# Projections of the first pair of the second attention made inside the experts' spreading stage

### What is the reference?

```python
# end of the layer 0 experts: o is spread back with the same weights that gathered it
out_tok = jnp.einsum('beo,bke->bkeo', o, vals).reshape(b, K * E, d)
out = jnp.zeros_like(x).at[jnp.arange(b)[:, None], flat_idx].add(out_tok)
...
x = x + _layernorm(_L0_ffn_ref(_layernorm(x, axis=-1), ...), axis=-1)
# layer 1 attention of _layernorm(x): 8 heads over 2 groups of keys and values, latent size 32
q = (x @ wq).reshape(Bq, Tq, N_KV, N_REP, HEAD_DIM)
k_lat = (x @ wk_down).reshape(Bq, Tq, N_KV, D_LAT)
v_lat = (x @ wv_down).reshape(Bq, Tq, N_KV, D_LAT)
k = jnp.einsum('bkhl,ld->bkhd', k_lat, wk_up)
v = jnp.einsum('bkhl,ld->bkhd', v_lat, wv_up)
scores = jnp.einsum('bqhrd,bkhd->bhrqk', q, k) * scale
...
probs = jax.nn.softmax(scores, axis=-1)
y = jnp.einsum('bhrqk,bkhd->bqhrd', probs, v)
y = y.reshape(Bq, Tq, N_HEADS * HEAD_DIM)
return y @ wo
```

### Which lines change?

`phase_ffn0` now also projects pair 0. In its last loop TensorE transposes the rows of pair n and then, for n from 2 to 6, makes one of the five projections (k_0, q_0, k_1, q_1, v) of pair 0 into the spreading's bank n - 2. VectorE copies them out: two before its work on the last pair, three behind it. Their places in SBUF are in arrays that live through both phases and that hold the experts' biases earlier. The turn "first" of attention 1 is gone, and the waits of its turns are counted without it. Apart from that, the weight products before the spreading are sorted: 8 of `wqT` with `wkuT`, then 8 of `wvuT` with `wo`, where they took turns before.

```diff
 E0, HID0, TOP0 = 32, 512, 8
 
 
+def first_pair_places(g):
+
+    q = g["at1_qk"][:, 0].rearrange("p a (v n) -> p a v n", v=KV1)
+    k = g["at1_qk"][:, 1].rearrange("p a (b n) -> p a b n", b=2)
+    return q, k, g["at1_val"][:, 0:2 * 4 * KV1 * LAT1].rearrange("p (a n) -> p a n", a=2)
+
+
 STEPS0, SLOTS0, SLOTS0_UP = E0 // 4, 5, 6
 GROUP0 = 32
 QUADS, PAIRS = B // 4, B // 2
...
         gate_b = g["cho"].at["gate_b"]
         w1 = ph.sb("w1", [128, SLOTS0_UP, 4, HID0])
         w2 = ph.sb("w2", [128, SLOTS0, 4, 4, C])
-        w1b = ph.sb("w1b", [128, STEPS0, HID0])
-        w2b = ph.sb("w2b", [128, STEPS0, C])
+        w1b = g["at1_qk"][:].rearrange("p a b n -> p (a b n)").rearrange("p (s n) -> p s n", s=STEPS0)
+        w2b = g["at1_val"][:].rearrange("p (s n) -> p s n", s=STEPS0)
+        first_q, first_k, first_val = first_pair_places(g)
         stats = ph.sb("stats", [128, NT, 6])
         mv = ph.sb("mv", [128, NT, 2])
         var = ph.sb("var", [128, NT])
...
                 last.then_inc(w_ready, 1)
                 of_outputs(0)
                 of_outputs(1)
+                def copy_projection(i):
+
+                    dve.wait_ge(pair_full, i + 1)
+                    name = FIRST_PAIR[i]
+                    if name == "v":
+                        nc.vector.tensor_copy(first_val[:, 0], spread_bank(i)[:, 0:256]).then_inc(pair_copied, 1)
+                    elif name[0] == "q":
+                        nc.vector.tensor_copy(first_q[:, 0, int(name[-1])], spread_bank(i)).then_inc(pair_copied, 1)
+                    else:
+                        nc.vector.tensor_copy(first_k[:, 0, int(name[-1])], spread_bank(i)).then_inc(pair_copied, 1)
+
                 for n in range(PAIRS):
                     if n + 2 < PAIRS:
                         of_outputs(n + 2)
                     add(n)
+                    if n == 0:
+                        dve.wait_ge(s_bias, STEPS0)
+                        dve.wait_ge(s_o, STEPS0)
+                    if n == PAIRS - 2:
+                        copy_projection(0)
+                        copy_projection(1)
                 nc.vector.tensor_copy(g["mask_b"][:], at1["mask"][:])
+                for i in range(2, len(FIRST_PAIR)):
+                    copy_projection(i)
 
             @block.scalar
             def _(act):
...
                 pe.wait_ge(g["at1"].loaded, g["at1"].all)
                 pe.wait_ge(s_o, STEPS0)
                 for head in range(2 * 4):
-                    v, r = head // 4, head % 4
                     mm(bank[:, 0, 32 * head:32 * head + 32], at1["wqT"][:, head, :], at1["wkuT"][:])
-                    last = mm(bank[32 * r:32 * r + 32, 1, C * v:C * v + C], at1["wvuT"][:], at1["wo"][:, head, :])
+                for v in range(KV1):
+                    for r in range(REP1):
+                        last = mm(bank[32 * r:32 * r + 32, 1, C * v:C * v + C], at1["wvuT"][:], at1["wo"][:, REP1 * v + r, :])
                 last.then_inc(wprod, 1)
 
                 def spread(n):
...
                     if n == 6:
                         pe.wait_ge(w_ready, 1)
                     spread(n)
+                def project_first_pair(i):
+
+                    name = FIRST_PAIR[i]
+                    pe.wait_ge(s_turned, i + 1)
+                    x = g["xT_all"][:, 0:2 * T]
+                    out = spread_bank(i)
+                    if name[0] == "k":
+                        for v in range(KV1):
+                            last = mm(out[:, T * v:T * v + T], at1["w_k"][:, v, :], x[:, T * int(name[-1]):T * int(name[-1]) + T])
+                    if name[0] == "q":
+                        blocks = out.rearrange("p (b h r x) -> p b h r x", b=2, h=2, r=REP1)
+                        columns = x.rearrange("c (b i x) -> c b i x", b=2, i=BLOCKS1)
+                        for r in range(REP1):
+                            for g_ in range(4):
+                                last = mm(blocks[32 * g_:32 * g_ + 32, :, :, r, :], g["w_qk"][:, int(name[-1]), 32 * r:32 * r + 32],
+                                          columns[:, :, g_:8 - g_:7 - 2 * g_, :])
+                    if name == "v":
+                        for k in range(4):
+                            last = mm(out[:, 64 * k:64 * k + 64], x[:, 128 * k:128 * k + 128], at1["w_v"][:])
+                    last.then_inc(pair_full, 1)
+
                 for n in range(PAIRS):
                     rows_turned(n)
-
-
+                    if 2 <= n < 2 + len(FIRST_PAIR):
+                        project_first_pair(n - 2)
+
+
+FIRST_PAIR = ["k_0", "q_0", "k_1", "q_1", "v"]
 KV1, REP1, HD1, LAT1 = 2, 4, 128, 32
 UNITS1 = 8
 BLOCKS1 = T // 32
...
 
 
     UNITS, PLAN = UNITS1, {0: ["k_0"], 2: ["k_1"], 3: ["q_0"], 4: ["q_1"], 5: ["y"], 7: ["v"]}
-    FIRST_PLAN = {0: ["k_0"], 2: ["k_1"], 3: ["q_0"], 4: ["q_1"], 7: ["v"]}
+    FIRST_PLAN = {}
     OF_BATCH = set()
     VALUES = {6: (0, 0), 0: (1, 1), 2: (2, 1), 4: (3, 1)}
 
...
         at = self.order[n] - 1
         if at >= 0:
             return next(m for m, i in self.order.items() if i == at), self
-        if self.mode == "first":
+        if self.mode == "second":
             return None
         before = self.before()
         return max(before.order, key=before.order.get), before
...
         w_k = g["at1"].at["w_k"]
         w_v = g["at1"].at["w_v"]
         w_qk, w_vo, mask_b = g["w_qk"], g["w_vo"], g["mask_b"]
-        q = ph.sb("q", [128, 2, KV1, 2, 2, 128])
-        k = ph.sb("k", [128, 2, 2, KV1, T])
-        val = ph.sb("val", [128, 2, 2, 2, KV1 * LAT1])
+        q, k, val = first_pair_places(g)
+        q = q.rearrange("p a v (b h x) -> p a v b h x", b=2, h=2)
+        k = k.rearrange("p a b (v t) -> p a b v t", v=KV1)
+        val = val.rearrange("p a (b t l) -> p a b t l", b=2, t=2)
         p = ph.sb("p", [128, RING1, 2, 384])
         nm = ph.sb("nm", [128, RING1, 4])
         z = ph.sb("z", [128, RING1, 4])
...
         ADD, MOMENTS, POWER, NORMALIZE = 7, 0, 1, 2
 
         def turns(engine, body):
-            body(Turn1("first", 0))
             body(Turn1("second", 0, 0))
             for i in range(1, N_TURNS - 1):
                 body(Turn1("body", i, i % 2))
...
                 def scores(u, t):
                     grp = u // 2
                     b, v = grp // 2, grp % 2
-                    if u == 0:
-                        pe.wait_ge(k_ready, 2 * (t.b + 1))
-                        pe.wait_ge(q_ready, 2 * (t.b + 1))
+                    if u == 0 and t.b:
+                        pe.wait_ge(k_ready, 2 * t.b)
+                        pe.wait_ge(q_ready, 2 * t.b)
                     if t.unit(u, 2) > 0:
                         pe.wait_ge(exp_ready, t.unit(u, 2))
                     for i in (1, 0):
...
                     units = t.unit(2 * grp + 1)
                     pe.wait_ge(evac_first, units)
                     pe.wait_ge(evac_second, units)
-                    pe.wait_ge(v_ready, t.b + 1)
+                    if t.b:
+                        pe.wait_ge(v_ready, t.b)
                     if 4 * t.b + grp > 0:
                         pe.wait_ge(o_ready, 4 * t.b + grp)
                     for tile in range(2):
...
         g["w_qk"], g["w_vo"] = main.sb("w_qk", [C, KV1, 128]), main.sb("w_vo", [128, KV1, C])
         g["mask_b"] = main.sb("mask_b", [128, 128 + 32], BF16)
+        g["at1_qk"], g["at1_val"] = main.sb("at1_qk", [128, 2, 2, 4 * T]), main.sb("at1_val", [128, STEPS0 * C])
         run(phase_ffn0)
         with ExitStack() as ffn1:
             l1 = Phase(nc, ffn1, "ffn1")
```

More of the change, by code:

```diff
@@ L1329, in phase_ffn0 @@
         wprod, w_ready, vo_ready = S("wprod"), S("w_ready"), S("vo_ready")
+        pair_full, pair_copied = S("pair_full"), S("pair_copied")
         def tokens(k):
@@ L1408, in _ @@
                     if q == 0:
-                        nc.gpsimd.memset(w1b[:], 0.0)
-                        nc.gpsimd.memset(w2b[:], 0.0).then_inc(bias_zero, 1)
+                        nc.gpsimd.memset(w1b, 0.0)
+                        nc.gpsimd.memset(w2b, 0.0).then_inc(bias_zero, 1)
                         nc.gpsimd.memset(merged[:], 0.0).then_inc(merged_zero, 1)
@@ L1832, in emptied @@
             i = int(n[-1]) if n[-1].isdigit() else 0
-            return {"k": (k_ready, 2 * t.pb + i + 1), "q": (q_ready, 2 * t.pb + i + 1), "v": (v_ready, t.pb + 1),
+            return {"k": (k_ready, 2 * t.b + i + 1), "q": (q_ready, 2 * t.b + i + 1), "v": (v_ready, t.b + 1),
                     "y": (s_stats, t.b)}[n[0]]
```

### Where does the old version spend its time?

How to read it: one execution, slowest core, us unless ns; L and a number is a source line. 1 busy time by engine, 2 the same in 40 slices (tenths; PEclk the granted TensorE clock), 3 DMA queues, 4 the chain that set the end, 5 groups by cost and what they waited for, 6 DMA issues and landing times. The chain is left out here.

```text
span 1711.7 us, 36446 instructions
## 1 busy us (share of the span) xinstructions
PE 1589.4 (93%) x11306; PEld 1095.5 (64%) x11306; DVE 1227.4 (72%) x5067; ACT 1056.1 (62%) x3708; POOL 818.6 (48%) x921
## 2 busy tenths in 40 slices
PE   6699999999999999999999999788399997999997
PEld 4466766676766766766766766445277775566664
DVE  6577788787787788778778777554457875566765
ACT  2277777787787777777777777421667775323331
POOL 2555555556556555556656655411636675100101
PEclk9899999999999999999999999988579999999999
DMA  5523223223222222222222222285000000000000
GB/s 168 146 69 73 50 66 75 51 63 74 55 63 70 58 63 70 57 65 69 60 61 71 60 63 52 95 233 194 1 2 2 2 3 1 1 13 7 13 7 13
DMA packets 77840, 100.96 MB, mean 59 GB/s; under 512 B 27177, under 2 KB 35922, under 8 KB 77202
## 3 DMA queue, kind: packets, MB, share of 16 engines
q1 hardware_dynamic: 77266, 98.11, 21.7%
q10 hardware_dynamic: 384, 0.52, 0.1%
HBM read 33.03 MB, written 6.82 MB: 23 GB/s over the span
## 5 line engine op out<-in xcount | busy, mean ns | idle before, releaser
L1084 ACT ACTIVATE at_p<-at_p,at_nm 128x256 f32<-128x256 f32 (+1 forms) x1024 | 455.7, 448 | 207.1 <-DVE at_nm L965 207.1
L831 POOL TENSOR_TENSOR at_p<-at_p,at_rz 128x512 f32<-128x512 f32 x384 | 399.6, 1042 | 355.4 <-DVE at_rz L972 351.3
L1124 PE MATMUL at_psS<-at_kk,at_qT 128*128 128x512 f32 (+1 forms) x1024 | 403.5, 496 | 3.8 <-DVE at_kk L898 3.2
L965 DVE CUSTOM_DVE_ANT_0 at_p<-at_psS,at_e_mask 128x256 f32<-128x256 f32 (+1 forms) x1024 | 312.6, 352 | 96.1 <-PE at_psS L1124 95.4
L1216 PEld LDWEIGHTS at_psT<-main_ident,at_p 128*128 128x128 f32 x1536 | 186.9, 141 | 98.8 <-issue 55.1
L1216 PE MATMUL at_psT<-main_ident,at_p 128*128 128x128 f32 x1536 | 232.8, 274 | 9.1 <-ACT l_pT L729 7.1
L1084 ACT ACTIVATION_READ_ACCUMULATOR at_p<-at_p,at_nm 128x1 f32 x1024 | 194.9, 190 | 0.0
L1124 PEld LDWEIGHTS at_psS<-at_kk,at_qT 128*128 128x128 f32 x1024 | 164.9, 191 | 28.6 <-issue 14.8
L2232 ACT ACTIVATE moe_s<-moe_ps,moe_e_b 128x512 f32<-128x512 f32 x80 | 55.0, 687 | 164.5 <-PE moe_ps L2392 164.4
L2392 PE MATMUL moe_ps<-main_xT_all,moe_e_w 128*128 128x512 f32 x320 | 151.8, 606 | 0.0
L1124 PE MATMUL at_psM<-at_nqT,l_w_q 96*128 96x256 f32 x512 | 131.8, 386 | 3.7 <-ACT at_kst L1033 3.0
(11 more groups left out here) (315 smaller groups left out, 3035.9 us busy)
## 6 DMA issues: line engine op xcount, KB each, us to landing
at_qT<-at_qst SPq DMA_DIRECT2D x504, 64.0 KB, 2.0
at_kk<-at_kst SPq DMA_DIRECT2D x384, 64.0 KB, 2.0
ffn_w<-w SPq DMA_DIRECT2D x16, 1024.0 KB, 10.7
ks_dram<-l_pT SPq DMA_DIRECT2D x12, 256.0 KB, 4.1
at_ksb<-ks_dram SPq DMA_DIRECT2D x16, 192.0 KB, 2.7
main_resid<-x SPq DMA_DIRECT2D x8, 256.0 KB, 4.6
out<-moe_out SPq DMA_DIRECT2D x8, 256.0 KB, 2.0
moe_e_w<-m_w SPq DMA_DIRECT2D x3, 640.0 KB
```

What stands on the lines that cost most here:

```text
L831: nc.gpsimd.tensor_tensor(pv, pv, rz[:, r, 0:n_].unsqueeze(2).to_broadcast([128, n_, 512 // n_]), ALU.mult).then_inc(norm_ready, 1)
L965: nc.vector.tensor_tensor_reduce(p[:, s % P_RING, w * i:w * i + w], psS[:, s % 2, w * i:w * i + w], mask[:, 256 - w:256], -1.0, FLT_MAX, A ...
L1084: last = nc.scalar.activation(seg, seg, ACT.Exp, bias=nm[:, r, i:i + 1], scale=-1.0, accum_out=z[:, r, i:i + 1])
L1124: return nc.tensor.matmul(out, lhsT, rhs, start=start, stop=stop, skip_group_check=True)
```

### How fast was the old version?

| What | Value |
|---|---|
| Median of 3 runs | 1704.97 us (1699.53 to 1707.07) |
| Profiled execution's own time | 1713.84 us |
| Its span in the profile | 1711.7 us |
| PE busy | 1589.4 us (93%) |
| DVE / ACT / POOL busy | 72% / 62% / 48% |
| Mean granted TensorE clock | 0.96 |
| `ffn_xn<-o_dram` loads, 64 KB each, issue to landing | 2.0 us median |

### What was expected?

TensorE was taken to set the end across the seam. Removing 13.6 us less 2.2 us of delay gave 11.4, sorting about 3 more, summed as 14; 1.5 us off for the clock gave 1692.5 us, range 1685 to 1699.

### Did it help?

The edit saved 0.78% of the run time.

The changed kernel takes 1694.02 us (median of 11 runs, 1688.12 to 1698.03), the kernel before in the same comparison 1706.31 us (1699.53 to 1710.52, 11 runs). The ratio is 0.9922 with a 95% interval of 0.9909 to 0.9935: 13.3 us faster, between 11.1 and 15.5 us (each is 1706.31 times the distance of the ratio from 1). The two medians themselves lie 12.3 us apart. The profiled execution took 1695.26 us, its span is 1693.2 us; with 1711.7 us before, the two spans differ by 18.5 us, more than the medians do. Part of that will turn out to be the clock in one execution.

What follows compares the result with a forecast made beforehand.

Steps and rivals of the forecast that it cites:

- The removed stretch: Start of attention 1, first projection to first scores: five serial tasks waiting on one bank's copies leave the path, 13.6 us.
- The delay of the last transposes: End of the spreading: q_1 and v, in gaps of 0.90 us, push the last transpose and its copy back about 2.2 us.
- The sorted products: Weight products before the spreading: sorting them takes 5 to 5.5 us instead of 8.4, about 3 us more gain.
- this limit: Start of the spreading: the sorting's gain is capped by its inputs landing near 1186 us.
- The clock: Early attention 1: if the rise from 0.50 stays at its old moment, 4 to 5 us return; 1.5 us taken off.
- The feared case: Early attention 1: the low clock lasts some 28 us longer with PE fully busy, losing 14 us: 1705 us.
- the place that pays: Gaps between the spreading's transposes: 2.5 to 3.6 us hold the first three projections, 2.04 us each for the k's; last gaps 0.90.

### Why was the prediction right, and which of its terms were not?

The forecast was 1692.5 us, the median is 1694.02, which is 12.3 us below the median of the kernel before; the ratio of the two, 0.9922, makes it 13.3 us. The main cause of the gain is the serial turn that is gone from behind the barrier: between the end of the spreading's last transpose and attention 1's first scores lay 15.70 us, five projections through one PSUM bank among them, and now lie 2.13 us. That is 13.57 us, and the measured gain is 13.3 us (11.1 to 15.5). With the products sorted and the same projections put into the gaps, but the turn kept, the kernel took 1708.81 us beside 1707.93 before (ratio 0.9990 to 1.0020): filling gaps gains nothing by itself.

**The removed stretch, 13.6 us: right.** It was read as the distance from the first projection to the first scores, and exactly this left the path.

**The delay of the last transposes, 2.2 us to be paid back: too large.** The forecast laid q_1 and v at low-clock lengths into gaps of 0.90 us. The traces show less. From the start of the third-last transpose to the start of the last one lie 4.25 us in the changed kernel and 4.04 before; up to the third-last the two run alike, 33.53 us from the first spreading product. In the kernel with the gaps filled and the turn kept it is 4.70 us, with the projections all behind the last transpose 4.21: a delay of 0.2 to 0.5 us. Over the whole stretch up to the end of the last transpose the changed kernel is even 0.3 us shorter (38.39 and 38.68 us). Part of the last projections and transposes ran at full clock. In the changed kernel's trace v took 1.00 us instead of 1.97 and the last two transposes 0.67 and 0.61 instead of 1.12, since the clock was 1.00 from 1221 us on.

**The sorted products, 3 us: the step that failed.** The traces of before and after show just these 3 us (8.41 to 5.38 us up to the first spreading product), but the 8.41 were one execution whose clock had fallen to 0.50, a mean of 0.55 over this stretch. With the old order put back into the changed kernel, the products ran at a clock of 1.00 and the stretch took 5.36 us; the time was 0.9921 of before, the whole change's 0.9922. The kernel before with nothing but the sorted products took 0.9992 of before (0.9978 to 1.0007), a gain of 1.4 us with anything from 3.8 less to 1.2 more in its interval. So the sorting is worth nothing that is clear of noise; the times alone would still allow the 3 us, the traces allow them only where the clock is low. Sorting does make the products themselves cheaper: at a clock of 1.00 all of them took 2.5 us (1176.06 to 1178.58 in the kernel with the projections last), but then TensorE stood 4.59 us waiting for the experts' outputs. In the four traces with sorted products the spreading waited for that load each time and began 4.81 to 7.11 us behind the first product, where the old order at full clock needs 5.36 us for itself. The forecast named this limit, but set it against 8.4 us, which the old order needs only when the clock is low. The Trainium skill, "TensorEngine Tiling (Array Packing)", section "Key Properties", says that changing the tiling mode drains TensorE; the traces agree for one direction, with a stop of 0.2 us (clock 1.00) to 0.4 us (clock 0.50) in the weight loads, PEld, at every return from the 128*32 products to the 128*128 ones in the old order. They show none on the way from 128*128 to 128*32, and none between sorted ones. One such load at each clock, from the old order in the changed kernel and from the kernel before, with the stop in brackets:

```profile
1182.29 0.30 PEld L1643 LDWEIGHTS ffn_bank<-at_e_wkuT,at_e_wqT 128*128 128x128 f32 x2 [0.20 <-issue]
```

```profile
1183.18 0.50 PEld L1615 LDWEIGHTS ffn_bank<-at_e_wkuT,at_e_wqT 128*128 128x128 f32 x2 [0.38 <-issue]
```

**The clock, 1.5 us taken off: nothing had to be taken off, though not quite in the way forecast.** The forecast asked whether the rise from half speed would move forward with the scores. It did: before, the clock rose some 20 us behind the first scores (they start at 1243.23, and the mean of 0.92 over 1262 to 1269.7 puts the rise at 1263.2 us), after, again some 20 us behind them (1224.95 and, by the 0.72 over 1244 to 1245.5, 1244.8), and the first attention turn took 26.47 and 25.93 us. But the clock was not at 0.50 until then: the first scores ran at 1.00, and a wait of 3.56 us behind them ended that. Nor are the 20 us a fixed distance: in two other traces, of the sorted products alone and of the projections last, the clock was back at 1.00 some 15 us behind the first scores, and the turn took 24.41 and 23.77 us. The feared case, 28 us more at half speed, did not come.

The sum with the terms as found: 13.6 minus 0.2 to 0.5 for the delayed transposes, some 13.2 us, and nothing that shows for the sorting, against 13.3 measured. The forecast's terms were 13.6, minus 2.2, plus 3, minus 1.5, which is 12.9; it rounded the sum to 14 on the way and came to 12.5. That this was near is in part luck: up to 3 us too much for the sorting stood against some 1.9 us too much for the delay and 1.5 us of caution.

**Where the gain would not have held as argued:** the forecast took the gaps for the place that pays. With the projections behind the last transpose, each in its own bank, the kernel was still 9.2 us faster than before (ratio 0.9925 to 0.9968). The path got back 6.4 us there (8.52 instead of 2.13 us from the last transpose to the first scores), not the 9.9 us that the five take at the low clock, since the back-to-back projections ran into full clock, and the attention turn behind them was 2.2 us shorter. The gaps are worth about 4 us of the 13.3 (the intervals of the two overlap). The rest goes with leaving the turn: its four waits for copies (3.7 us) and the low clock that its projections ran at are gone. How these share the other 9.2 us was not tried.

### What carries over to other kernels?

A short serial turn that only starts a pipeline can be made in the stage before, if that one has banks free already, as here for some 13 us; count its whole distance on TensorE's timeline, waits included. A stretch read from one profile next to a DMA or a clock change needs the granted clock beside it: here 3 us of products were the clock of one execution, and a second trace of the same products showed 5.36 us instead of 8.41. Ask for each shortened stretch what TensorE waits for next: here the load of the experts' outputs, which took back what sorted products saved.

### What did the runs show of the hardware that was not expected?

The clock went up and down inside the seam. In the changed kernel it was 1.00 when attention started, then TensorE stood 3.56 us for the first exponentials, and came back at 0.50, where it stayed for over 13 us although TensorE was fully busy (6.80 of 6.80 us from 1231.20 us on, then 6.00 of 6.00 us). The timelines of GpSimd (POOL) and ScalarE (ACT) in the changed kernel show what it waited for:

```profile
1224.98 2.66 POOL L1907 MEMSET at_p<- 128x3072 f32 x1
```

```profile
1227.67 0.59 ACT L2035 COPY main_at_qk<-at_psM 128x512 f32<-128x512 f32 x1 [4.23 <-POOL at_p L1907]
1228.28 1.28 ACT L2040 ACT_TABLE_LOAD   x1
1229.57 0.29 ACT L2040 ACTIVATE at_p<-at_psS,at_nm 128x32 f32<-128x32 f32 x1
```

A clearing of `at_p` on GpSimd (2.66 us from 1224.98) and the table load come behind the barrier, one after the other. The kernel before has both too, but there the turn "first" covered most of the clearing, and TensorE stood 2.19 us in the same place instead of 3.56. The Trainium skill, "ScalarE: Activation LUTs", section "What ACT_TABLE_LOAD costs", gives about 1283 ns for a load; the row has 1.28 us. Moving either ahead of the barrier was not tried.

The same code met different clocks in different executions: the alternating products ran at 0.55 in the mean in one trace and at 1.00 in another, and the kernels with the turn "first" took 26.47, 24.41 and 26.90 us for the attention turn behind it. Differences of 2 to 3 us between single traces of this seam are thus not to be put down to an edit without the clock beside them. Whole executions show the same: of the 11 of the changed kernel the quickest, 1688.12 us, had a mean granted clock of 0.976, the slowest, 1698.03 us, of 0.964.
